# Token tiles of 56, 56, 112, 112, 112 rows, four gate and up jobs in the tail, one swap product for the denominators

### What is the reference?

```python
S, H, NH, T = 56, 256, 16, 1500                     # B = 8 sequences
q, k, v = proj(norm(x), Wq), proj(ctx, Wk), proj(ctx, Wv)
p = softmax(clip(q @ k.T / 4) masked)               # per head
x = x + layernorm(rs * (p @ v @ Wo.T + bo))
h = norm(x)
s = sigmoid(h @ gate_w); pick = top6(top4_groups(s + bias))
pos = rank of the (token, expert) pair in the expert, over all 448 tokens; kept if pos < CAP
x = x + sum(pick, w * (silu(h @ Wg[e]) * (h @ Wu[e])) @ Wd[e]) + shared(h)
```

### What was edited?

Tiles 1 to 4 now cover 56, 112, 112 and 112 rows, so that only one tile is left for the tail. Jobs 13 to 16 leave step 4 of rounds 3 to 6 (later jobs move up) and run in the tail. VectorE reads the attention output from PSUM directly and forms both the sums (`own[:, 0]`) and the denominators (`own[:, 1]`), and one product with one matrix takes the place of two swap products and one identity product.

```diff
-TILES = ((0, S), (S, TT), (S + TT, TT), (S + 2 * TT, TT), (S + 3 * TT, S))
+TILES = ((0, S), (S, S), (TT, TT), (2 * TT, TT), (3 * TT, TT))
-LAST_OF = (0, 2, 4, 6, 7)
+LAST_OF = (0, 1, 3, 5, 7)
-JOB_STEPS_OF = {2: (4, 5), 3: (0, 4, 5), 4: (0, 4, 5), 5: (0, 4, 5), 6: (0, 4, 5), 7: (0, 4, 5)}
+JOB_STEPS_OF = {2: (4, 5), 3: (0, 5), 4: (0, 5), 5: (0, 5), 6: (0, 5), 7: (0, 4, 5), B: (0, 5, 0, 5)}
...
 # sync: weights of the down projection
-            loads += [(job_steps[JOBS - RAW + wd_slot(p)], 1, (load_down, p)) for p in range(2)]
-            for p in (2, 3, 6, 7, 4, 5):
+            for p in (2, 3, 4, 5, 1, 0, 6, 7):
                 load_down(p)
...
 # ScalarE
-            def save_output(b):
-                act.wait_ge(pv_done, (b + 1) * TC)
...
-                nc.scalar.copy(o_sb[:, b % 2], o_psum).then_inc(o_saved, 1)
...
-            save_output(B - 1)
+            gate_up_saved(JOBS - 3)
             silu_shared()
             for i in range(FIN):
                 silu_part(i)
+                if i < FIN - 1:
+                    gate_up_saved(JOBS - 2 + i)
             nc.scalar.activation(warm[:], ident[0:1, 0:1], ACT.Exp)
-            tokens_turned(NT - 2)
-            exp_logits(NT - 2)
...
 # VectorE
+            def masked(i, y):
+                return side_sb[:, (i + y) % 2:(i + y) % 2 + 1]
...
             def attention_output(b):
-                dve.wait_ge(o_saved, b + 1)
-                step(nc.vector.scalar_tensor_tensor(out=own[:], in0=o_sb[:, b % 2, 0], scalar=side_sb[:, 0:1], in1=o_extra[:, b, 0],
...
-                step(nc.vector.scalar_tensor_tensor(out=own[:], in0=o_sb[:, b % 2, 1], scalar=side_sb[:, 1:2], in1=own[:],
...
+                if b:
+                    dve.wait_ge(pv_done, (b + 1) * TC)
+                    for i in (1, 0):
+                        ins = nc.vector.scalar_tensor_tensor(out=own[:, i], in0=o_psum[:, 0], scalar=masked(i, 0), in1=o_extra[:, b, i],
+                                                             op0=ALU.mult, op1=ALU.add)
+                    step(ins)
+                    for i in (1, 0):
+                        nc.vector.scalar_tensor_tensor(out=own[:, i], in0=o_psum[:, 1], scalar=masked(i, 1), in1=own[:, i],
+                                                       op0=ALU.mult, op1=ALU.add).then_inc((o_saved, den_ready)[i], 1)
...
                 dve.wait_ge(den_psum, b + 1)
                 nc.vector.reciprocal(rden[:], den_bank).then_inc(den_read, 1)
...
+            route(NT - 2, 2)
             attention_output(B - 1)
-            token_first(NT - 2)
             dve.wait_ge(silu_ready, 1)
             nc.vector.tensor_tensor(sh_gu[:, 0], sh_gu[:, 0], sh_gu[:, 1], ALU.mult).then_inc(hid_ready, 1)
             token_delta(NT - 1)
-            token_second(NT - 2)
             token_moments(NT - 1)
             hidden_part(0)
             token_first(NT - 1)
             hidden_part(1)
             token_second(NT - 1)
-            route(NT - 2, 0)
             hidden_part(2)
-            route(NT - 2, 1)
             hidden_part(3)
-            route(NT - 2, 2)
             for stage in range(3):
                 route(NT - 1, stage)
...
 # TensorE
             def denominators(b):
-                pe.wait_ge(o_saved, b + 1)
+                pe.wait_ge(den_ready, b + 1)
                 token_bank_next(den_read, b + 1)
-                swap_products(o_sb[:, b % 2], o_extra[:, b]).then_inc(den_psum, 1)
+                mm(den_bank, swap_sb[:], own[:, 1], start=True, stop=True).then_inc(den_psum, 1)
...
+            gate_up(JOBS - 3)
             denominators(B - 1)
+            gate_up(JOBS - 2)
             project_output(NT - 1)
-            turn_tokens(NT - 2)
-            logits(NT - 2)
+            gate_up(JOBS - 1)
+            gate_up(JOBS)
             turn_hidden(0)
             turn_tokens(NT - 1)
             logits(NT - 1)
```

More of the change, by code:

```diff
@@ L47 @@
 TT = 2 * S
-TILES = ((0, S), (S, TT), (S + TT, TT), (S + 2 * TT, TT), (S + 3 * TT, S))
+TILES = ((0, S), (S, S), (TT, TT), (2 * TT, TT), (3 * TT, TT))
 NT = len(TILES)
-LAST_OF = (0, 2, 4, 6, 7)
-FIRST = S + TT
-REST = TOK - FIRST
+LAST_OF = (0, 1, 3, 5, 7)
 E, TOPK, F = 64, 6, 96
@@ L102, in build @@
         bv_cols = sb("bv_cols", [128, KH, TT])
-        swap_sb = sb("swap_sb", [128, 2, 128])
+        swap_sb = sb("swap_sb", [128, 128])
         bo_bc = sb("bo_bc", [TT, H])
@@ L130, in build @@
         room_b = sb("room_b", [128, 2 * NT * H])
-        room_c = sb("room_c", [128, 2 * KH * (TT + S)])
+        room_c = sb("room_c", [128, 4 * KH * TT])
         room_r = sb("room_r", [128, 4 * KH * KP], F32R)
@@ L153, in build @@
         g_ctx = room_b[:, 0:KH * KP].rearrange("p (k t) -> p k t", k=KH)
-        clean_a = room_c[:, 0:KH * (TT + S)].rearrange("p (j t) -> p j t", j=KH)
-        clean_m = room_c[:, KH * (TT + S):].bitcast(I32).rearrange("p (j t) -> p j t", j=KH)
+        clean_a = room_c[:, 0:2 * KH * TT].rearrange("p (j t) -> p j t", j=KH)
+        clean_m = room_c[:, 2 * KH * TT:].bitcast(I32).rearrange("p (j t) -> p j t", j=KH)
         cT_hi = place(room_r, 2 * KH * KP).rearrange("p (b k t) -> p b k t", b=2, k=KH)
@@ L171, in build @@
         p_sb = room_p[0:KC + 1, 0:3 * NH * S].rearrange("p (b r j x) -> p b r j x", b=3, r=ROW_TILES, j=KH)
-        o_sb = room_b[:, 1664:1664 + 4 * PR].rearrange("p (b y x) -> p b y x", b=2, y=2)
         o_extra = sb("o_extra", [128, B, 2, PR])
-        own = sb("own", [128, PR])
+        own = sb("own", [128, 2, PR])
         rden = sb("rden", [128, PR])
@@ L229, in build @@
         s_psum, exp_done, p_ready, pv_done, o_saved = (sem(n) for n in ("s_psum", "exp_done", "p_ready", "pv_done", "o_saved"))
-        den_psum, den_read, aoT_ready = sem("den_psum"), sem("den_read"), sem("aoT_ready")
+        den_ready, den_psum, den_read, aoT_ready = sem("den_ready"), sem("den_psum"), sem("den_read"), sem("aoT_ready")
         bv_ready, bias_psum, bias_saved = sem("bv_ready"), sem("bias_psum"), sem("bias_saved")
@@ L238, in build @@
         hT_psum, hT_saved, y_half = sem("hT_psum"), sem("hT_saved"), sem("y_half")
-        g_step, g_qT, g_copied, g_den = sem("g_step"), sem("g_qT"), sem("g_copied"), sem("g_den")
+        g_step, g_qT = sem("g_step"), sem("g_qT")
         g_loaded, g_c_hi, g_c, g_k_psum, g_k, g_v_psum, g_v, g_q, g_s_psum, g_exp, g_p, g_pv, g_saved = (
@@ L279, in logit_bank @@
         def logit_bank(t, rows):
-            return PS[0:rows, T_BANK, 384:384 + E] if t != NT - 2 else PS[0:rows, O_BANK, 0:E]
+            return PS[0:rows, T_BANK, 384:384 + E]
         def chunk_rows(c):
@@ L326, in build @@
         TILES_OF_QUERIES = ((1,), (2,), (3, 4))
-        QUERIES = (slice(0, S), slice(S, FIRST), slice(FIRST, FIRST + TT), slice(FIRST + TT, TOK))
-        QUERIES_OF = (0, 1, 1, 2, 2, 3, 3, 3)
+        QUERIES = (slice(0, S), slice(S, TT), slice(TT, 2 * TT), slice(2 * TT, TOK))
+        QUERIES_OF = (0, 1, 2, 2, 3, 3, 3, 3)
         def gu_bank(job):
@@ L502, in _ @@
                         token_roots(t, True)
-            token_roots(NT - 2, False)
             token_roots(NT - 1, True)
@@ L565, in values @@
                     copy_values(KC + 1, V_BANK[1], v % 2, 2, 1).then_inc(v_ready, 1)
-            def save_output(b):
-                act.wait_ge(pv_done, (b + 1) * TC)
-                after(act, aoT_ready, b - 1)
-                after(act, den_psum, b - 1)
-                nc.scalar.copy(o_sb[:, b % 2], o_psum).then_inc(o_saved, 1)
             def tokens_turned(t):
@@ L625, in first_side @@
                 if hc == 1:
-                    turned_saved(2, QUERIES[1], token_columns(TT))
+                    turned_saved(2, QUERIES[1], token_columns(S))
                     values(0, 1)
@@ L639, in first_side @@
                 if hc == 5:
-                    turned_saved(4, QUERIES[3], token_columns(TT + S))
+                    turned_saved(4, QUERIES[3], token_columns(2 * TT))
                     values(1, 1)
@@ L692, in _ @@
                 first_side(2 * c + 1)
-            save_output(0)
             act.wait_ge(flag_ready, 1)
@@ L698, in _ @@
                 for c in range(TC):
-                    if u > 1 and c == 0:
-                        save_output(u - 1)
                     if u * TC + c + 1 < B * TC:
@@ L856, in clip, with blocks_kept @@
                 ins.then_inc(p_ready, 1)
-            def attention_output(b):
+            def masked(i, y):
+                return side_sb[:, (i + y) % 2:(i + y) % 2 + 1]
+            def blocks_kept(dst, step):
+                for i in (1, 0):
+                    ins = nc.vector.tensor_scalar(dst[:, i], o_psum[:, 0], masked(i, 0), None, ALU.mult)
+                step(ins)
+                for i in (1, 0):
+                    ins = nc.vector.scalar_tensor_tensor(out=dst[:, i], in0=o_psum[:, 1], scalar=masked(i, 1), in1=dst[:, i],
+                                                         op0=ALU.mult, op1=ALU.add)
+                return ins
```

(35 more changed lines are left out.)

### Where does the old version spend its time?

The page is one execution under the profiler, slowest core; times in us unless marked ns, Lnnn a source line. Parts: engine busy times, 40 slices in busy tenths (PEclk is TensorE's granted clock), DMA queues, the critical chain, the costliest instruction groups (busy, mean ns, idle before and its releaser), DMA issues. The chain is left out here.

```text
span 184.9 us, 4545 instructions; the slowest of 8 cores (181.5 to 184.9 us)
## 1 busy us (share of the span) xinstructions
PE 146.8 (79%) x1816; PEld 108.4 (59%) x1816; DVE 113.5 (61%) x348; ACT 91.4 (49%) x157; POOL 33.7 (18%) x39
## 2 busy tenths in 40 slices
PE   0648980699895699999998999998999434949990
PEld 0547860598664589578568568567564223815660
DVE  2864374502895991787673597494677898866100
ACT  2236744229349247756946946945453942510000
POOL 5331310200900420400420220132000212000000
PEclk9999998559999659999999999999999975675999
DMA  6891476999955411793698896393189997000000
GB/s 122 244 285 70 128 196 164 342 320 319 310 184 136 150 50 14 241 297 129 213 327 269 266 307 234 100 284 132 21 300 350 315 307 248 0 4 0 0 4 23
DMA packets 11166, 34.23 MB, mean 185 GB/s; under 512 B 2124, under 2 KB 5396, under 8 KB 11140
## 3 DMA queue, kind: packets, MB, share of 16 engines
q1 hardware_dynamic: 10294, 33.84, 58.6%
q10 hardware_dynamic: 846, 0.05, 0.4%
HBM read 33.83 MB, written 0.06 MB: 183 GB/s over the span
## 5 line engine op out<-in xcount | busy, mean ns | idle before, releaser
L542 ACT ACTIVATE room_p<-PS,sc_bias,sc_scale 125x896 f32<-125x896 f32 (+1 forms) x24 | 26.3, 1097 | 9.6 <-PE PS L1165 9.4
L1147 PE MATMUL PS<-room_r,room_w 128*128 128x376 f32 x96 | 24.0, 395 | 4.4 <-DVE room_r L944 2.6
L1156 PE MATMUL PS<-room_w,room_r 128*125 128x256 f32 (+1 forms) x144 | 23.8, 316 | 0.0
L1147 PEld LDWEIGHTS PS<-room_r,room_w 128*128 128x128 f32 x96 | 18.9, 222 | 8.0 <-issue 4.9
L426 POOL TENSOR_TENSOR rstd<-var_eps,neg_half 112x1 f32<-112x1 f32 (+2 forms) x13 | 9.0, 692 | 77.7 <-DVE var_eps L786 77.7
L855 DVE TENSOR_SCALAR room_p<-room_p 125x896 f32<-125x896 f32 (+1 forms) x24 | 21.3, 897 | 3.0 <-ACT room_p L542 2.6
L1286 PE MATMUL PS<-w_raw,ownT 128*64 128x384 f32 x128 | 23.1, 495 | 0.0
L1156 PEld LDWEIGHTS PS<-room_w,room_r 128*125 128x125 f32 (+1 forms) x144 | 20.5, 210 | 1.5 <-issue 0.6
L1165 PE MATMUL PS<-q_bd,k_sb 32*125 32x112 f32 (+1 forms) x384 | 18.5, 310 | 2.4 <-issue 1.5
L522 ACT ACTIVATE room_x<-room_x 128x1125 f32<-128x1125 f32 x16 | 18.4, 1151 | 0.0
L834 DVE TENSOR_SCALAR room_x<-head_sum,keep 128x2 f32<-128x2 f32 x8 | 1.8, 228 | 26.4 <-ACT room_x L522 26.4
(11 more groups left out here) (148 smaller groups left out, 219.1 us busy)
## 6 DMA issues: line engine op xcount, KB each, us to landing
w_raw<-in_wgu SPq DMA_DIRECT2D x16, 768.0 KB, 8.8
room_x<-in_head SPq DMA_DIRECT2D x16, 562.5 KB, 5.3
w_raw<-in_wd SPq DMA_DIRECT2D x4, 768.0 KB, 8.2
room_x<-in_tail SPq DMA_DIRECT2D x8, 375.0 KB, 8.1
room_x<-in_wd SPq DMA_DIRECT2D x2, 768.0 KB, 9.3
room_p<-in_wd SPq DMA_DIRECT2D x2, 768.0 KB, 13.3
x_sb<-in_x SPq DMA_DIRECT2D x1, 448.0 KB, 10.0
room_a<-in_wq SPq DMA_DIRECT2D x1, 256.0 KB, 3.1
```

Of the source, the lines that this page charges most:

```text
L542: return nc.scalar.activation(p[0:rows].rearrange("p r j x -> p r (j x)"), score_banks(rows), ACT.Exp, bias=sc_bias[0:rows, b, chunk:chunk ...
L1147: ins = mm(PS[:, j, 0:KP], w, c, start=(i == 0), stop=(i == len(terms) - 1))
L1156: ins = mm(dst, x, w, start=(i == 0), stop=(i == len(terms) - 1))
```

### How fast was the old version?

| | before |
|---|---|
| median of 3 runs | 187.37 us (187.23 to 188.26) |
| the profiled execution | 186.95 us, span 184.9 us on its slowest core |
| busy, share of the span: TensorE, VectorE, ScalarE, GpSimd | 146.8 us (79%), 113.5 us (61%), 91.4 us (49%), 33.7 us (18%) |
| bytes moved | 34.23 MB, mean 185 GB/s |

### What was predicted before the run?

TensorE was taken to pace the late loop and a VectorE chain the tail. The loop gains about 7.5 us (5.8 plus 4.2 less 2.5), the tail 1.5: 187.4 - 7.5 - 1.5 = 178.4 us, between 174.5 and 182.5.

### Did it help?

New time over old: 1.127, so slower.

| | before | after |
|---|---|---|
| median | 187.81 us (187.23 to 190.56, 4 runs) | 211.92 us (210.37 to 213.62, 4 runs) |
| ratio to before, 95% interval | | 1.127 (1.115 to 1.139) |
| the profiled execution | 186.95 us, span 184.9 us | 213.62 us, span 211.6 us |
| TensorE busy | 146.8 us | 151.8 us |
| matmuls | 1816 | 1784 |

A forecast was written before the change was run, and what follows sets the result against it.

The forecast's parts named there:

- The output path: In the loop: one denominator product replaces three, 0.6 us a batch, 4.2 us over seven batches, before 2.5 us taken off.
- four jobs, 5.8 us: Late batch loop: TensorE sets the pace, so four gate and up jobs leaving it save 5.8 us, 1.44 us each.
- The tail: After the loop, a VectorE chain: about 5 us of routing, residual and normalisation fall out, four jobs enter; 1.5 us kept.
- The 2.5 us taken off: In the loop: cost allowed for one more 112-row tile and for VectorE's four operations releasing the attention output's bank.
- The way to the other side: Tail grows by 8 us, attention output waits eat most of the loop's gain: 189 us; slower by over 0.5% had 0.04.

### Why was the prediction wrong?

The forecast was 178.4 us, 5% faster, with a chance of 0.04 for slower; the kernel took 211.9, 13% slower.

**The main cause, shown.** The product for the denominators stands directly behind the scores in TensorE's program. Before, it read a copy that ScalarE made as soon as the attention output was complete. After, it reads what VectorE forms, and VectorE comes to that point late: in rounds 2 to 6 it waits for ScalarE's head sum (2.4 to 5.3 us), normalises or routes a tile, clips the next scores, and only then serves the product; in round 1 its last sum alone takes 2.85 us, beside a GpSimd operation of 2.87. TensorE idles for 4.4 to 6.1 us in each of rounds 2 to 6, for 4.1 in round 1 and for 0.4 in round 7, 29.7 us in all, and after such a stretch the granted clock is 0.50, so that the gate and up job behind it (rounds 3 to 6) takes 2.67 to 2.83 us and not 1.51. The kernel before with that wait added and nothing else went from 187.52 to 214.27 us; the new output path alone gave 211.69, and the changed kernel with ScalarE's copy and the old products took 188.98. Moving the product behind the first key products in TensorE's order gave back 9.5 us. No run moved the sums ahead of the routing and the clip in VectorE's order, so what such a change would give back stays open.

**The output path was put at 1.7 us gained: one product instead of three, 0.6 us a batch and 4.2 in all, less 2.5 for the bank that VectorE now releases and one more tile in the loop.** This is the step that failed. The change of engine was priced as a few operations more in front of the release of a PSUM bank, and the wait of the product for VectorE stands in no term. What it did was to put a queue of other work on VectorE between two TensorE instructions. In place of 1.7 us gained stand 23.9 us lost, measured with the output path changed alone. The saving on the products themselves is real but smaller: at the full clock the three take 0.85 us of TensorE's time in a round of the kernel before (120.03 to 120.88) and the one takes 0.41 after (162.96 to 163.37), 0.44 a batch.

```profile
162.96 0.47 PE L1218 MATMUL PS<-own,swap_sb 128*128 128x112 f32 x2 [0.43 <-DVE own L864]
...
163.37 1.51 PE L1270 MATMUL PS<-w_raw,ownT 128*64 128x384 f32 x8
```

The new path alone (211.69 us, 209.28 to 213.79) and the wait alone (214.27, 213.13 to 221.91) are too near each other, on two chips, to show this saving in the time.

**TensorE is busy for 42.34 of 43 us late in the loop, so what it loses there the loop loses: four jobs, 5.8 us.** The busy share was read rightly and the conclusion did not follow. With the tiles changed and the old output path, moving the four jobs took the kernel from 190.78 to 188.98 us, 1.8 us (on two chips, where the kernel before took 187.52 and 187.83). On one core, three of the four rounds that lost a job became 0 to 0.3 us shorter: TensorE then waited 0.9 to 1.3 us at their end for ScalarE's copy of the attention output, for which it had not waited with the jobs in place. ScalarE's own work, its exponentials, head sums and casts, takes about as long as TensorE's up to that point; that this chain paces those rounds is read from the traces and was not tested by shortening it.

**The tail was to shorten by 1.5 us.** From the last denominator product to the end it shortened by 4.8 us with the tiles alone, and by some 3.8 with the four jobs in it as well (by 5.2, of which 1.4 are the job that now runs ahead of that product). The loop paid for it: with the tiles alone rounds 2, 3 and 7 became 9.5 us longer (1.3, 4.7 and 3.5), and the kernel came out 3.3 us slower. The 2.5 us taken off for the added tile and the bank together were too little for that as well. Which of the things that the new tiles move into these rounds lengthens them, no run isolates.

**The way to the other side: a longer tail, and waits for the attention output that eat most of the loop's gain, 189 us.** This sentence came near the mechanism. It priced the waits at the gain of the loop and not at what the trace of the kernel before gave: VectorE's sums were complete 2.8 to 3.4 us after the start of the product in each of rounds 1 to 6, 19.2 us with round 7. With the wait added alone, TensorE's idle time before the product grew by 19.5 us and the kernel by 26.8; the rest, some 7 us, is an estimate of what the lower clock cost. The tail did not grow: from the last product to the end of the span it took 35.2 us on one core of the kernel after and 41.3 on one of the kernel before.

### What carries over to other kernels?

When an in-order engine's instruction changes its producer, look up in the trace when the new producer reaches that place in its own program and is done there, not only what its operations cost: here the sums that were now needed were complete about 3 us after the start of the product in six of seven rounds of the kernel before, 19 us together, and the wait alone then cost 26.8. Here each wait of TensorE cost its own length and then a stretch at half the clock behind it. An engine busy for 98% of a stretch need not be the only thing that paces it; of the four jobs taken from it, worth 5.8 us of its busy time, the kernel got back 1.8.

### What did the runs show of the hardware?

- The clip of 125 x 896 elements on VectorE takes 0.63 us alone and 2.59 to 2.61 us where GpSimd's 128 x 752 subtraction (1.76 us) runs at the same time; in rounds with both it lies directly in front of the sums that the product needs. Where the subtraction meets a routing operation of VectorE instead, that one is stretched: 112 x 8 elements take 1.12 us and end at 146.06, within 0.03 us of the subtraction's end, against 0.17 us elsewhere. The Trainium skill, "SBUF — State Buffer", section "SBUF: two separate sides", says that a VectorE operation in a two-port mode, or with two inputs in SBUF while GpSimd reads SBUF, and a GpSimd operation take a shared pair of ports as an exclusive lock, held for the whole instruction by the one that starts first. By that rule, the trace agrees as to the lock: the clip outlasts the subtraction by 0.5 us. It does not show who came first: the clip starts 0.35 us ahead of the subtraction, but behind the start of another GpSimd operation of 0.72 us. No run here takes GpSimd's operations away.
- TensorE's granted clock was 0.50 behind an idle stretch of 2.9 us as well as behind 4.6 us. It falls late in the wait or at its end: in the wait of 2.9 us it was 1.00 up to 0.4 us before the end and 0.60 in the last 0.35 us, in the one of 4.6 us (the last long one) 1.00 to the end, and in the wait of round 4 (4.58 us) it was 0.50 already in the last 1.5 us. TensorE is idle then, so the cost shows only behind the wait.
